# Two transformer blocks on eight cores: an earlier first product and routing, identity products, and two later steps at the end

### Which function is being tuned?

```python
xn = layernorm(x)
q, k, v = xn @ Wq + bq, xn @ Wk + bk, xn @ Wv + bv            # 32 heads of q, 8 of k and v, repeated 4 times
attn = softmax(einsum('bsdh,bseh->bsde', q, k) / 4)            # 16 x 16 for each token
ffn = xn @ W.T + b + (xn @ A[:r].T @ B[:, :r].T)               # r of 8, 16, 32, 64, picked by the gate
x = x + einsum('bsde,bseh->bsdh', attn, v) + ffn
xn = layernorm(x)
q, k, v = rope(xn @ wq.T), rope(xn @ wk.T), xn @ wv.T          # 32 heads of 16
y = causal_softmax(q @ k.T / 4) @ v
x = x + y @ wo.T + sum_of_2_of_4_experts(gates * (xn @ A.T) @ B.T)
```

### What was edited?

GpSimd puts the first half product of block 0 ahead of block 1's reciprocal deviation. VectorE puts `routing(0)` one weight chunk sooner, and `routing(2)` ahead of the second `attended` half. TensorE gets products of a bf16 identity with itself (512 columns each), whose result nobody reads: 2 ahead of the bias products, 8 between `turn1(0)` and `sub1(0)`, 5 ahead of the last weight chunk of the first projection, 2 and 1 around the last transpose. In the plan the last SHIFT comes at x = 52 at the earliest, and `LESS 0` two steps behind `TURN 0` instead of one.

```diff
--- before.py
+++ after.py
@@ -145,14 +145,15 @@
         if kb == LAG and u:
             plan.append(("OUT", u - 1))
 
-        while given < min(len(queue), rate * (x + 1)) and x >= (queue[given][1] - FIRST + 1) * T + 2:
+        while given < min(len(queue), rate * (x + 1)) and x >= (queue[given][1] - FIRST + 1) * T + 2 \
+                and (queue[given] != ("SHIFT", GROUPS - 1) or x >= PROJECT_AT[0] - 1):
             plan.append(queue[given])
             given += 1
         for i in range(NQT):
             if x == PROJECT_AT[i]:
                 assert given == len(queue)
                 plan.append(("TURN", i))
-            elif x == PROJECT_AT[i] + 1:
+            elif x == PROJECT_AT[i] + NQT - i:
                 plan.append(("LESS", i))
     return plan + [("PROJ", 0, 1 + 3 * DONE_C + n) for n in range(3)] + [("HALF", 1)]
 
@@ -527,10 +528,11 @@
                         g.affine_select(out=rows, in_=rows, compare_op=ALU.not_equal, fill=1.0, base=0,
                                         pattern=[[-1, HG], [-HG, HD]], channel_multiplier=1).then_inc(S["spread_r"], 1)
             pool.wait_ge(S["spread_r"], 2 * NT)
-            rstd_of(1, 1)
             for t in range(T):
                 products_qk(t, 0)
 
+                if t == 0:
+                    rstd_of(1, 1)
                 if 2 < t < T - 1:
                     rstd_of(t - 2, 2)
                 products_qk(t, 1)
@@ -755,14 +757,29 @@
                                              start=(c == 0 and a == 0), stop=(c == CH - 1 and a == 1))
                     last.then_inc(S["m_full"], 1)
 
+            def spin(bank, n):
+
+                for _ in range(n):
+                    te.matmul(bank.rearrange("p (j q) -> p j q", j=4), identb[:, :], identb[:, :].unsqueeze(1).broadcast_to([P, 4, P]),
+                              start=True, stop=True, skip_group_check=True)
+
+            pe.wait_ge(S["consts"], 6)
+            spin(b_kt, 2)
             pe.wait_ge(S["one_row_r"], 1)
             pe.wait_ge(S["bias_in"], 16)
             te.matmul(b_own, one_row, bias_row[:, n_bias:], start=True, stop=True)
             te.matmul(b_p2[:, 0:n_bias], one_row, bias_row[:, 0:n_bias], start=True, stop=True).then_inc(S["bias_full"], 1)
             pe.wait_ge(S["consts"], 8)
             turn1(0)
+            spin(b_kt, 8)
             sub1(0)
-            project1(0, {2 * c: lambda c=c: pe.wait_ge(w0_low, c + 1) for c in range(CH)})
+
+            def low0_in(c):
+                if c == CH - 1:
+                    spin(b_kt, 5)
+                pe.wait_ge(w0_low, c + 1)
+
+            project1(0, {2 * c: lambda c=c: low0_in(c) for c in range(CH)})
             for t in range(T):
                 step(t)
 
@@ -998,9 +1015,11 @@
 
 
             pe.wait_ge(S["x_read"], len(X_AT))
+            spin(ps[:, S_RING + 1, :], 2)
             pe.wait_ge(S["s_read"], len(S_EVENTS))
             last_c = ps[:, S_RING, 0:P]
             te.transpose(last_c, on[:, 1].rearrange("p h d -> p (h d)")[:, DONE_C * P:], ident[:, :]).then_inc(S["tc_full"], 1)
+            spin(ps[:, S_RING + 1, :], 1)
             pe.wait_ge(S["onh_r"], NQT + 2)
             te.matmul(last_c, negr[:, :], on_p[0][:, 1, DONE_C, :], start=False, stop=True,
                       skip_group_check=True).then_inc(S["tc_sub"], 1)
@@ -1426,8 +1445,8 @@
                     sums(b)
                     attended(b, 0)
                     first_sum(t)
+                    routing(t + 1)
                     attended(b, 1)
-                    routing(t + 1)
                     second_sum(b)
                     stats(b, 2)
                     low_of(t, 0)
@@ -1519,7 +1538,7 @@
             dve.wait_ge(S["bias_r"], 1)
             dve.wait_ge(S["wq_sum"], CH + 1)
             for c in range(CH):
-                if c == 2:
+                if c == 1:
                     routing(0)
                 elif c == 3:
                     stats(1, 1)
```

### What does the profiler show before the change?

One profiled execution on the slowest core, in us unless ns is written; L12 is line 12 of the kernel. 1 busy time (PEld: TensorE's weight loads), 2 busy tenths in 40 slices (PEclk: granted clock), 3 DMA queues, 4 the chain that ended last, 5 costly groups with the idle time before them and its releaser, 6 DMA issues.

```text
span 253.4 us, 4949 instructions; the slowest of 8 cores (252.3 to 253.4 us)
## 1 busy us (share of the span) xinstructions
PE 229.5 (91%) x1713; PEld 156.7 (62%) x1713; DVE 201.1 (79%) x487; ACT 131.9 (52%) x246; POOL 121.4 (48%) x135
## 2 busy tenths in 40 slices
PE   4588697899989999999988999999999999999993
PEld 1355465578767777878856666666556566556651
DVE  2585789899999998978989978799899999883112
ACT  3475773753734728262162562565565566776220
POOL 4707692786496978997831159312112111155100
PEclk9999997999999999999999999999999999999996
DMA  6998009720022200203305457766866364000002
GB/s 120 296 256 279 6 18 246 175 62 0 3 62 63 48 14 6 58 0 73 70 17 119 104 96 140 132 100 134 160 127 118 72 128 162 9 3 3 0 3 83
DMA packets 31063, 22.60 MB, mean 89 GB/s; under 512 B 22164, under 2 KB 25524, under 8 KB 30646
## 3 DMA queue, kind: packets, MB, share of 16 engines
q1 hardware_dynamic: 30334, 21.72, 36.5%
q0 software_dynamic: 704, 0.56, 1.7%
HBM read 17.62 MB, written 4.46 MB: 87 GB/s over the span
## 4 chain that ended last, share of the span: by engine, by line
PE 65%; DVE 17%; issue 5%; POOL 5%; DMA 3%; ACT 3%; SPq 1%; POOLq 0%; DVEq 0%; ACTq 0%
PE ps L598 23%; PE ps L866 8%; PE ps L800 8%; PE ps L842 7%; PE ps L604 3%; DMA raw<-in_w0r 3%; POOL prod_qk L503 3%; PE ps L610 3%; DVE ps L1326 3%; PE ps L927 2%; DVE ps L1308 2%; PE ps L848 1%; PE ps L691 1%; PE ps L724 1%; POOL prod_av L514 1%
## 5 line engine op out<-in xcount | busy, mean ns | idle before, releaser
L1222 ACT ACTIVATE probs<-ps 128x1024 f32<-128x1024 f32 (+3 forms) x64 | 43.8, 709 | 30.3 <-PE ps L842 18.0
L576 POOL TENSOR_SCALAR_AFFINE_SELECT probs<-probs 128x512 f32<-128x512 f32 x16 | 10.2, 637 | 64.3 <-ACT probs L1222 64.3
L503 POOL TENSOR_TENSOR prod_qk<-qkv 128x1024 f32<-128x1024 f32 x16 | 37.9, 2381 | 4.4 <-DVE ps L1326 3.2
L1547 DVE CUSTOM_DVE_ANT_0 masked<-ps,stair 128x512 bf16<-128x512 f32 x56 | 36.9, 688 | 3.8 <-PE ps L800 3.3
L514 POOL TENSOR_TENSOR prod_av<-pe,qkv 128x1024 f32<-128x1024 f32 x15 | 35.5, 2387 | 6.9 <-ACT pe L1101 6.9
L800 PE MATMUL ps<-k_stk,q_stk 96*128 96x512 bf16 x88 | 30.2, 384 | 0.5 <-DVE pmx L1547 0.2
L842 PE MATMUL ps<-q_stk,k_stk 98*128 98x256 bf16 (+5 forms) x256 | 30.2, 232 | 0.0
L842 PEld LDWEIGHTS ps<-q_stk,k_stk 98*128 98x128 bf16 x256 | 20.1, 98 | 10.4 <-issue 1.4
L479 POOL TENSOR_TENSOR rstd<-vare,neg_half 128x1 f32<-128x1 f32 x16 | 8.8, 551 | 36.2 <-DVE vare L1272 33.8
L866 PE MATMUL ps<-probs,vpad 128*32 128x256 f32 (+5 forms) x512 | 24.3, 306 | 0.0
L1062 ACT CAST part<-ps 128x512 bf16<-128x512 f32 x30 | 17.5, 585 | 10.8 <-PE ps L610 6.7
(11 more groups left out here) (210 smaller groups left out, 532.7 us busy)
## 6 DMA issues: line engine op xcount, KB each, us to landing
kparts<-part SPq DMA_DIRECT2D x16, 192.0 KB, 3.4
xs<-in_x SPq DMA_DIRECT2D x8, 256.0 KB, 6.8
k_stk<-kparts SPq DMA_DIRECT2D x4, 384.0 KB, 5.2
k_stk<-kparts SPq DMA_DIRECT2D x10, 128.0 KB, 4.7
k_stk<-kparts SPq DMA_DIRECT2D x6, 192.0 KB, 4.4
raws<-in_wq SPq DMA_DIRECT2D x4, 256.0 KB, 5.3
raws<-in_wff SPq DMA_DIRECT2D x4, 256.0 KB, 8.8
raws<-in_wk SPq DMA_DIRECT2D x1, 1024.0 KB, 8.5
```

The source lines that it names most:

```text
L503: g.tensor_tensor(prod_qk[:, d:d + h], q[:, d:d + h].unsqueeze(2).broadcast_to([P, h, HD, HKV]), k.unsqueeze(1).broadcast_to([P, h, HD, HK ...
L1222: sc.activation(probs[:, n % P_RING, :, q0:QS], src, ACT.Exp, scale=SM_SCALE).then_inc(S["x_read"], 1)
L1547: v.tensor_tensor_reduce(masked[:, k % 2, :], src, stair[:, :], 1.0, -3.0e38, ALU.add, ALU.max, col).then_inc(S["s_read"], 1)
```

### How fast was the old version?

| what | value |
|---|---|
| time, median of 3 runs | 255.66 us (254.78 to 270.15) |
| profiled execution | 255.1 us; span 253.4 us, cores 252.3 to 253.4 us |
| busy, share of the span | PE 91%, VectorE 79%, ScalarE 52%, GpSimd 48% |
| PE busy in the first six fortieths (38 us) | tenths 4 5 8 8 6 9 |
| mean granted clock, eight cores | 0.983 to 0.996 |
| granted clock, 40 to 45 us and 243 us to the end | 0.66 and 0.74; 1.00 in each other stretch |

### What was predicted before the run?

To about 50 us a chain of hand-overs was taken to bound the kernel, then TensorE to about 243 us. Terms of 2.0, 0.3, 0.5 and 0.2 made 3.0 us: 255.4 to 252.4 us, range 250.4 to 255.2.

### Did it help?

The kernel now needs 0.66% less time.

The changed kernel took 255.36 us at the median where the kernel before took 256.21 us in the same comparison; the ratio is 0.9934 with a 95% interval of 0.9911 to 0.9957, so 1.7 us (1.1 to 2.3 us) are gone. Both medians include some disturbed executions of over 267 us, which the ratio leaves out; without them the medians are 254.56 and 256.00 us. The measured 255.36 us lies 0.16 us above the top of the predicted range, while the direction held.

What follows compares the result with a forecast made beforehand.

Steps and rivals of the forecast that it cites:

- the gains of the start reach the end: Whole kernel: what the change wins by 50 us should reach the end, as TensorE is over 97% busy to about 243 us.
- the product starts at about 17 us: GpSimd, block 0: the first product starts at about 17 instead of 21.06 us and ends at 19.4, before the rstd's input arrives.
- the second half comes one product (2.35 us) sooner: GpSimd, block 0: with the first product done early, the second ends one product, 2.35 us, sooner.
- 2 us of it stay, limited by block 1's projection: Behind GpSimd's product: scores, exponentials, first product with v and wk split gain about 2 us, limited by block 1's first projection.
- TensorE's clock costs nothing behind the first projection: TensorE after the first projection: the forecast named no later fall of the clock there and put no cost on one.
- the start's identity products give 0.5 us: TensorE, first projection: eight matmuls from 13.76 us run faster, five added products take back most; 0.5 us, counted inside the 2.0.
- the earlier routing of block 2 gives 0.3 us: VectorE, block 2: routing ahead of a 1.2 us reduction shrinks TensorE's 1.79 us wait by about 1 us; 0.3 us counted.
- the end's two steps give 0.5 us and the shift may lose by its DMA: Plan's end: the subtraction's 0.60 us wait goes behind another block; 0.5 us, some perhaps lost to the later shift's DMA.
- the end's own identity products give a few tenths: TensorE at the end: identity products are worth a few tenths, counted as 0.2 us.

### Why was the prediction right in direction and wrong in size?

The main cause of the measured 1.7 us is two gains that stand apart. The later two steps of the plan gave 1.0 us: with them alone the kernel's ratio was 0.9965 (0.9938 to 0.9992), and the median core went from the 49th to the 57th block of exponentials in 8.56 us instead of 9.57 us. The rest came mainly from GpSimd's earlier product, 0.9 us when made alone (ratio 0.9963, 0.9943 to 0.9982). In the changed kernel it was held back on three of the eight profiled cores by TensorE's lower clock level at 20 to 24 us, which costs 1.2 us there; the time is that of the slowest core. Other executions show the same two kinds of cores. In the profiled one those three cores, and no others, had a mean granted clock under 0.988. In the 18 executions that the ratio counts, 45 core records lie at 0.982 to 0.987 with a median span of 251.5 us, and 91 at 0.989 and above with 250.5 us. Two errors of the forecast partly cancelled, which is luck: the start gave the median core 0.6 to 0.85 us instead of 2 us, and the plan's steps gave twice their 0.5 us. The low level is not all that makes a core the slowest: core 2 of the profiled execution stayed at the higher level and took 251.5 us too, as its last chunk of w came 0.6 to 1.3 us behind the others'.

**That the gains of the start reach the end: right.** The median core's lead was 0.57 us at 115 us and 0.85 us at 222 us. TensorE and VectorE are too full in between to give it back.

**That the product starts at about 17 us: right. That the second half comes one product (2.35 us) sooner: nearly.** The product started at 17.40 us instead of 20.55, the second half 1.94 us sooner.

**That 2 us of it stay, limited by block 1's projection: the step that failed.** The forecast took 2 us as the limit that block 1's projection sets. The limit was named rightly and mis-sized. TensorE's last four matmuls of that projection ran from 26.22 for 0.98 us in the kernel before, so they ended at 27.20 us, and the routing that needs them started at 28.45 us (VectorE of the same core, core 6):

```profile
28.45 0.42 DVE L1277 TENSOR_TENSOR qkv<-ps,biases 128x256 f32<-128x256 f32 x1
```

No more than 1.25 us could be won, whatever the product did. On cores at the higher clock level 1.1 us was won (block 1's mask 14.42 us behind the last low chunk of w, the last piece of that weight that VectorE splits, instead of 15.54). That chain runs through VectorE's last low chunk of wff, TensorE's products with it, and block 1's projection, and nothing in the change shortens it.

**That TensorE's clock costs nothing behind the first projection: the other half of the same failure.** The forecast priced the identity products of the start as a quicker first projection and put a later fall of the clock at nothing, without a reason. In the changed kernel core 4 had 0.66 of full speed from 20 to 25 us, after idle times of 1.45 and 0.87 us; three matmuls took 1.48 us where core 5, at the higher level, took 0.87 us, and VectorE waited 2.08 us for TensorE where core 5 waited 0.86. Before the change such a fall (one core of eight had it) was hidden, because GpSimd's products ended later than TensorE even then. With the product ahead, block 1's mask stood 15.62 us behind the last chunk of w on the three low cores: all the gain was gone on them. Nine further identity products in just those idle times took this low stretch away on all eight cores, cost nothing (the real matmuls started at the same times), and brought the kernel to 252.06 us, ratio 0.9878 (0.9855 to 0.9900), which is clear of the changed kernel's 0.9934 (0.9911 to 0.9957). With them the slowest core was 0.3 us above the median core (250.3 and 250.0 us, medians of five runs); in the changed kernel it was 1.9 us above (252.8 and 250.9 us). The Trainium skill, page "TensorE: Matmul & The Clock Gate", section "What's actually happening", says of TensorE that "the default state is throttled, and activity releases the throttle"; by that rule filled idle time keeps the level, and these traces agree: with it filled none of the eight cores was low between 19 and 37 us, without it three were.

**That the start's identity products give 0.5 us: not shown.** Alone they left block 1's mask at 29.03 us (28.96 before) with a ratio of 0.998 (0.9963 to 0.9996); without them the changed kernel's ratio was 0.9951 (0.9909 to 0.9994). They raised the clock some 5 us sooner, but the last chunk of w comes by DMA, and the five products ahead of it took the rest: the last matmul of the first projection started at 16.14 us, and at 16.15 us before. Nor are they needed for the low level at 20 us: without them four of eight cores fell to it and a fifth had not yet left it. A theory that they bring it on fell with that run.

**That the earlier routing of block 2 gives 0.3 us: wrong in sign, and small.** With both routings put back the second sum of block 0 came 10.05 us behind block 1's mask instead of 10.27. VectorE has the same work in both orders. The multiplication that needs the second reduction's result starts 1.32 us behind that reduction's start in the changed kernel; with the routings put back the routing stands between the two and starts after 1.13 us. So the routing had filled 0.2 us of waiting, and now nothing does. The earlier routing of block 0 also puts block 1's statistics off by 0.43 us. Both together cost 0.4 us on cores at the higher level, which the ratios do not resolve (0.9923 and 0.9934).

**That the end's two steps give 0.5 us and the shift may lose by its DMA: mis-sized by half.** It gave 1.0 us, of which TensorE's own timeline shows both parts. From the transposes of `TURN 0` to the first scores of the last group it took 1.87 us instead of 2.65: not only the wait of 0.60 us went, but also what the subtraction's lonely start and the next issue cost. From the last OUT to `TURN 0` it took 2.24 us instead of 2.47. No wait for the shift's DMA appeared.

**That the end's own identity products give a few tenths: right for the median core, more on some.** From the last exponentials to the last output sum it took 6.07 to 6.09 us on each of the 32 cores traced with these three products (four kernels). On the 32 traced without them it took 6.13 to 6.15 us on 21 and 6.44 to 6.83 us on 11, which are the cores whose clock fell to the low level 4.2 to 5.2 us ahead of the end of their span. With the products no core's clock fell so early. TensorE of core 6 before the change, then of core 4 behind it:

```profile
248.59 0.74 PE L1008 MATMUL ps<-wo_hi,on_hi 128*128 128x512 f32 x1
249.12 0.63 PE L1008 MATMUL ps<-wo_lo,on_hi 128*128 128x512 f32 x1
```

```profile
247.07 0.44 PE L1027 MATMUL ps<-wo_hi,on_hi 128*128 128x512 f32 x1
247.35 0.40 PE L1027 MATMUL ps<-wo_lo,on_hi 128*128 128x512 f32 x1
```

Set against 6.09 us, that is 0.06 us on three cores of the kernel before and 0.35 to 0.74 us on the other five. This is a comparison of traces; no run took them alone out or in.

**What stays open.** Which core falls to the low level is not foreseen by these traces; with one order of work some cores do and others do not. A further loss was not traced at all. In 7 of the 18 executions of the changed kernel that its ratio counts, one or two cores (8 records of 144) had a mean clock of 0.969 to 0.973 and a span of 253.7 to 254.5 us. These executions took 255.46 to 256.27 us, the other eleven 253.86 us at the median. No trace was taken of one, so what these cores lost, and where, is not known; none of the five executions with the idle time filled had such a core. They are part of the 1.9 us by which the slowest core stood above the median core: in the eleven others it was 1.3 us (252.1 and 250.9 us).

### What carries over to other kernels?

Before an engine's work is moved ahead, write down when the second input of the next consumer is ready: the lead can't be larger than the gap between the two (here 1.25 us, not 2.35). When a chain through another engine is shortened, idle times of TensorE that were harmless become the critical ones; look at all cores, and fill the idle time just ahead of that chain rather than the one farthest from it. A metric of the slowest of eight cores gives a gain only once the last core has it.

### What did the hardware show that was not expected?

- Two idle pieces of only 1.45 and 0.87 us, with real matmuls between them, stood ahead of 3.4 us at 1.2 GHz, on three cores of eight. On the other five, with the same idle pieces, the clock stayed at 2.4 GHz there.
- The granted clock is shown as 1.00 from 0 to 20 us, but the durations say otherwise: the same four matmuls of 452 columns took 1.71 us at 15.43 us and 0.98 us at 26.22 us in the kernel before. At the start of a span the matmul durations are the better clock.
- Nine identity products, 2.3 us of busy TensorE in idle time, put block 1's mask on all eight cores where the cores without the low level had it (14.42 us behind the last chunk of w), 1.2 us ahead of the three low ones.
- Where the low stretch falls decides its price: at 20 us it cost 1.2 us, between 37 and 52 us nothing (block 7's mask within 0.1 us on cores with and without it), and 4 to 5 us ahead of the end 0.35 to 0.74 us.
